# Patch sums of a vision tower dealt to four column tiles of TensorE

### What does this kernel compute?

```python
pooled = x.reshape(64, 12, 14, 16, 14, 16).sum(axis=(3, 5))
h = jnp.einsum('bcij,ce->bije', pooled, channel_weights).reshape(64, 196, 192)
h = h + attn(layernorm(h))        # q and k normalised per head, softmax, projection
h = h + experts_attn(layernorm(h))  # qkv + top-2 low-rank experts, softmax, projection
```

### What was edited?

The patch sums become two steps. Step 0s takes groups of four pixels: 16 matmuls of 392 columns (98 tokens by four pixels) with a 96 x 32 matrix, group j to the 32 columns (and PSUM partitions) j of the array, one half of the tokens to each of two banks. VectorE's new step 0r adds the four pixels of both banks (128 x 784 to 128 x 196). The new 0p is one f32 matmul of 196 columns with a 128 x 128 matrix, which adds the four tiles and spreads the 12 channels to the places they had; VectorE's 0p then copies where it reduced. 0s stands after 3q0 on TensorE, 0r after 2n on VectorE. The load of the next image waits for 0s instead of 0p.

```diff
@@ -55,14 +55,14 @@
 ORDER = {
     "pe": """
 2t0 5a0 5a1 2t1 2t2 5a2 5a3 2t3 2t4 1p0 2t5 1p1 4t0 4t1 5e0 5a4 5a5 4t2 4t3 2a0 5e1 2a1 5g 2a2 4t4 4t5 2a3
-2e0 2a4 5n 2a5 4b0 3x 4b1 2e1 4b2 3g 5m 2g 4b3 4b4 5o 3d 4b5 2n 3q0 3v0 4u0 4u1 3q1 2m 3v1 0p 4u2 2o
+2e0 2a4 5n 2a5 4b0 3x 4b1 2e1 4b2 3g 5m 2g 4b3 4b4 5o 3d 4b5 2n 3q0 0s 3v0 4u0 4u1 3q1 2m 3v1 0p 4u2 2o
 """.split(),
     "act": """
 2t0 5a0 5a1 2t2 5a2 5a3 2t4 1p0 1p1 4t0 5a4 5a5 4t2 2a0 2a1 5g 2a2 4t4 2a3 2a4 2a5 3x 3g 5m 2g 3d 1c 3q0 3v0
 4u0 4u1 3q1 2m 3v1 3c 4u2
 """.split(),
     "vec": """
-2t1 2t3 2t5 4t1 1s 4t3 1f 4t5 3l 5n 4b0 4b1 4b2 3g 4b3 4b4 4b5 5o 4k 2n 1w 1z 0p 3w 2o 3z
+2t1 2t3 2t5 4t1 1s 4t3 1f 4t5 3l 5n 4b0 4b1 4b2 3g 4b3 4b4 4b5 5o 4k 2n 0r 1w 1z 0p 3w 2o 3z
 """.split(),
     "pool": """
 2r 2v 5r 5v 4r 4v 1h 1y 3x 3y
@@ -124,7 +124,8 @@
 
         ident = sb("ident", [128, 128])
         ident16 = sb("ident16", [128, 128], BF16)
-        pool_sel = sb("pool_sel", [ROWS, 2, 128])
+        part_sel = sb("part_sel", [ROWS, 2, 32])
+        spread = sb("spread", [128, 128])
         row_of = sb("row_of", [ROWS, CG])
         cw_row = sb("cw_row", [CHAN, EMBED])
         cw_mid = sb("cw_mid", [CHAN, EMBED])
@@ -226,6 +227,8 @@
         zeroed = sem("zeroed")
 
         x_loaded = [sem(f"x_loaded{k}") for k in range(2)]
+        parts_summed = sem("parts_summed")
+        part_sums_ready = sem("part_sums_ready")
         pooled_raw = sem("pooled_raw")
         pooled_split = sem("pooled_split")
         first_proj = sem("first_proj")
@@ -354,7 +357,7 @@
 
             def steps(name, i, b, odd):
                 if name == "0q" and not (isinstance(b, int) and b + 1 >= BATCH):
-                    sp.wait_ge(pooled_raw, b)
+                    sp.wait_ge(parts_summed, b)
                     load_x(b + 1, 1 - odd)
                 if name == "5o":
                     sp.wait_ge(result_ready, b + 1)
@@ -627,15 +630,23 @@
                 k = int(name[0]) // 3
                 part = name[1]
                 n = int(name[2]) if len(name) > 2 else 0
+                if name == "0s":
+
+                    pe.wait_ge(x_loaded[odd], 96 * b + (96 if odd else 192))
+                    for s in range(2):
+                        t_banks[s].take(pe, i, [(part_sums_ready, 1, 1, 0)])
+                        for c in range(2):
+                            for j in range(4):
+                                mm = nc.tensor.matmul(bank(T0 + s)[32 * j:32 * j + 32, 0:4 * HALF], part_sel[:, c],
+                                                      x_rows[odd][:, c, s * HALF:s * HALF + HALF, 4 * j:4 * j + 4],
+                                                      start=c == 0, stop=c == 1, skip_group_check=True)
+                    mm.then_inc(parts_summed, 1)
                 if name == "0p":
 
-                    pe.wait_ge(x_loaded[odd], 96 * b + (96 if odd else 192))
+                    pe.wait_ge(part_sums_ready, b + 1)
                     t_banks[1].take(pe, i, [(pooled_split, 1, 1, 0)])
-                    for c in range(2):
-                        for w in range(0, PATCH, 2):
-                            mm = nc.tensor.matmul(bank(T1)[:, 0:2 * TOK], pool_sel[:, c], x_rows[odd][:, c, :, w:w + 2],
-                                                  start=c == 0 and w == 0, stop=c == 1 and w == PATCH - 2)
-                    mm.then_inc(pooled_raw, 1)
+                    nc.tensor.matmul(bank(T1)[:, 0:TOK], spread[:], pooled_full[:], start=True, stop=True
+                                     ).then_inc(pooled_raw, 1)
                 if part == "p" and name != "0p":
 
                     pe.wait_ge(pooled_split, b + 1)
@@ -737,6 +748,7 @@
                                                   start=c == 0, stop=c == 1)
                     mm.then_inc(projected[k], 1)
 
+            steps("0s", -1, 0, 0)
             steps("0p", -1, 0, 0)
             iterations(pe, "pe", steps, t_banks + s_pairs + a_banks)
 
@@ -749,7 +761,7 @@
                 fills[0] += 1
 
             fills = [0]
-            for ap in (cw_slots[:], cwT_slots[:], pool_sel[:], w_two[:], values[0][:],
+            for ap in (cw_slots[:], cwT_slots[:], part_sel[:], spread[:], w_two[:], values[0][:],
                        values[1][:], split[0][:], split[1][:], probs[1][:], max_parts[:], x2T[:], nothing[:]):
                 fill(ap, 0.0)
             dve.wait_ge(setup_vec, fills[0])
@@ -766,9 +778,12 @@
             nc.vector.tensor_reduce(row_of[:], ident[0:ROWS, 0:ROWS].rearrange("p (k c) -> p c k", c=CG), X, ALU.add
                                     ).then_inc(setup_vec, 1)
             dve.wait_ge(setup_vec, n)
+            for c in range(2):
+                nc.vector.tensor_copy(part_sel[:, c, CG * c:CG * c + CG], row_of[:])
             for r, _ in POOL_SLOTS:
-                for c in range(2):
-                    nc.vector.tensor_copy(pool_sel[:, c, r + CG * c:r + CG * c + CG], row_of[:])
+                for j in range(4):
+                    nc.vector.tensor_copy(spread[32 * j:32 * j + 32, r:r + CHAN],
+                                          ident[32 * j:32 * j + 32, 32 * j:32 * j + CHAN])
                 nc.vector.tensor_copy(cw_slots[:, r:r + CHAN], ident[0:CHAN, 0:CHAN])
 
             for part in range(3):
@@ -829,13 +844,19 @@
             nc.vector.scalar_tensor_tensor(out=w_one[:], in0=w_lo[:], scalar=part_mask[:, 2:3], in1=w_one[:],
                                            op0=ALU.mult, op1=ALU.add).then_inc(w_one_ready, 1)
 
+            def sum_parts(b):
+                dve.wait_ge(parts_summed, b + 1)
+                dve.wait_ge(pooled_raw, b)
+                nc.vector.tensor_reduce(pooled_full[:].rearrange("p (s t) -> p s t", s=2),
+                                        bank(T0, 2).rearrange("p (s c) -> p s c", s=2)[:, :, 0:4 * HALF].rearrange(
+                                            "p s (t w) -> p s t w", w=4), X, ALU.add).then_inc(part_sums_ready, 1)
+
             def split_pooled(b):
 
                 dve.wait_ge(pooled_raw, b + 1)
                 pool_steps.start(b)
                 raw = pooled_full[:]
-                pool_steps.link(dve, nc.vector.tensor_reduce(
-                    raw, bank(T1)[:, 0:2 * TOK].rearrange("p (t w) -> p t w", w=2), X, ALU.add))
+                pool_steps.link(dve, nc.vector.tensor_copy(raw, bank(T1)[:, 0:TOK]))
                 pool_steps.link(dve, nc.vector.tensor_copy(pooled[:], raw))
                 pool_steps.link(dve, nc.vector.tensor_tensor(pooled_rest[:], raw, pooled[:], ALU.subtract))
                 pool_steps.link(dve, nc.vector.tensor_copy(pooled[64:128], pooled_rest[64:128]))
@@ -939,12 +960,15 @@
                 rsqrt(links, rs1[:, at], var1[:, at], nt1[:, at]).then_inc(rs1_ready, 1)
                 links.end()
 
+            sum_parts(0)
             split_pooled(0)
 
             def steps(name, i, b, odd):
                 k = int(name[0]) // 3
                 part = name[1]
                 n = int(name[2]) if len(name) > 2 else 0
+                if name == "0r":
+                    sum_parts(b)
                 if name == "0p":
                     split_pooled(b)
                 if name in ("1s", "1f"):
```

### What does the profiler show before the change?

One profiled execution on the slowest core, in us unless ns is written; L12 is line 12 of the kernel. 1 busy time (PEld: TensorE's weight loads), 2 busy tenths in 40 slices (PEclk: granted clock), 3 DMA queues, 4 the chain that ended last, 5 costly groups with the idle time before them and its releaser, 6 DMA issues.

```text
span 3277.1 us, 71546 instructions
## 1 busy us (share of the span) xinstructions
PE 2877.8 (88%) x25526; PEld 2061.8 (63%) x25526; DVE 2182.8 (67%) x5200; ACT 1551.3 (47%) x2689; POOL 703.4 (21%) x777
## 2 busy tenths in 40 slices
PE   5798898898898898898898898988988988988986
PEld 3566666666666666666666666666666666666664
DVE  5567667667667666676676676676676676676674
ACT  1345445445445455455455455454454454454453
POOL 1112212212212212212212222122122122122121
PEclk8899999999999999999999999999999999999988
DMA  6212212212212212212212222222122122122000
GB/s 138 60 35 62 61 33 61 62 33 61 62 33 61 62 33 61 62 34 61 55 40 61 52 44 61 47 49 61 42 54 61 36 60 61 33 61 62 5 5 6
DMA packets 204416, 166.17 MB, mean 51 GB/s; under 512 B 18006, under 2 KB 204366, under 8 KB 204366
## 3 DMA queue, kind: packets, MB, share of 16 engines
q1 hardware_dynamic: 204366, 165.49, 22.5%
HBM read 155.81 MB, written 9.63 MB: 50 GB/s over the span
## 4 chain that ended last, share of the span: by engine, by line
PE 53%; DVE 39%; issue 7%; ACT 1%; DVEq 1%; POOL 0%; ACTq 0%; POOLq 0%
PE psum L636 20%; PE psum L681 8%; PE psum L584 7%; DVE split L861 5%; DVE split L859 4%; PE psum L684 4%; DVE smax L1013 4%; PE psum L621 3%; PE psum L606 3%; DVE x L978 3%; DVE qk_rest L850 2%; DVE heads L867 2%; PE psum L710 2%; PE psum L719 1%; DVE nt L886 1%
## 5 line engine op out<-in xcount | busy, mean ns | idle before, releaser
L636 PE MATMUL psum<-x_rows,pool_sel 96*128 96x392 f32 x2048 | 689.2, 492 | 8.7 <-DVE w_one L829 8.7
L584 PE MATMUL psum<-ident,split 98*128 98x98 bf16 x6144 | 444.4, 237 | 270.8 <-DVE heads L867 256.0
L450 ACT ACTIVATE probs<-psum 98x784 f32<-98x784 f32 x768 | 609.5, 839 | 68.9 <-PE psum L606 64.2
L433 POOL TENSOR_TENSOR split<-qk_rest,split 98x384 bf16<-98x384 f32 x256 | 235.1, 939 | 1796.2 <-DVE split L852 1796.2
L606 PE MATMUL psum<-heads 128*98 128x196 bf16 x4608 | 577.2, 255 | 43.5 <-ACT probs L450 26.3
L584 PEld LDWEIGHTS psum<-ident,split 98*128 98x128 bf16 x6144 | 401.0, 116 | 330.8 <-DVE heads L867 269.3
L636 PEld LDWEIGHTS psum<-x_rows,pool_sel 96*128 96x128 f32 x2048 | 382.7, 188 | 285.3 <-DVE w_one L829 9.0
L606 PEld LDWEIGHTS psum<-heads 128*98 128x98 bf16 x4608 | 399.2, 125 | 226.0 <-issue 128.1
L462 ACT COPY heads<-psum 128x784 bf16<-128x784 bf16 x384 | 315.7, 822 | 362.1 <-PE psum L584 362.1
L837 DVE TENSOR_REDUCE pooled_full<-psum 128x196 f32<-128x392 f32 x64 | 36.2, 566 | 661.8 <-PE psum L636 661.8
L506 ACT COPY heads<-psum 32x784 bf16<-32x784 bf16 x192 | 148.4, 803 | 613.8 <-PE psum L710 605.4
(11 more groups left out here) (141 smaller groups left out, 3348.6 us busy)
## 6 DMA issues: line engine op xcount, KB each, us to landing
x_rows<-in_x_dram SPq DMA_DIRECT2D x768, 196.0 KB, 4.1
out_dram<-result SPq DMA_DIRECT2D x64, 147.0 KB
heads<-n_L_attn_qkv_weight_dram SPq DMA_DIRECT2D x1, 432.0 KB, 4.2
heads<-in_L_ffn_W_qkv_dram SPq DMA_DIRECT2D x1, 432.0 KB, 6.0
nat_b<-in_L_ffn_B_lora_dram SPq DMA_DIRECT2D x6, 48.0 KB, 4.3
nat_proj<-_L_attn_proj_weight_dram SPq DMA_DIRECT2D x1, 144.0 KB, 4.5
nat_proj<-in_L_ffn_W_proj_dram SPq DMA_DIRECT2D x1, 144.0 KB, 4.6
nat_a<-in_L_ffn_A_dram SPq DMA_DIRECT2D x1, 96.0 KB, 6.1
```

Of the source, the lines that this page charges most:

```text
L450: nc.scalar.activation(probs[k][0:HALF, g % 2, 2 * (p % 2):2 * (p % 2) + 2, :], src, ACT.Exp, scale=SCALE).then_inc(exped[k], 1)
L584: mm = nc.tensor.transpose(to[:, at:at + HALF], split[k][:, 1 - a, s, 2 * u + h, :], ident16[0:HALF, 0:HALF])
L636: mm = nc.tensor.matmul(bank(T1)[:, 0:2 * TOK], pool_sel[:, c], x_rows[odd][:, c, :, w:w + 2], start=c == 0 and w == 0, stop=c == 1 and w ...
```

### How long did it take before?

| | |
|---|---|
| time, median of 3 runs | 3279.77 us (3279.18 to 3280.31) |
| the profiled execution's own time | 3279.03 us |
| its span, first to last instruction | 3277.1 us |
| TensorE (PE) busy | 2877.8 us, 88% |
| VectorE (DVE) busy | 2182.8 us, 67% |
| ScalarE (ACT) busy | 1551.3 us, 47% |
| GpSimd (POOL) busy | 703.4 us, 21% |
| chain that ended last | PE 53%, DVE 39%, issue 7% |
| mean granted TensorE clock | 0.923 |

### What happened to the run time?

Faster: a run takes 12.9% less time than it did.

The changed kernel takes 2856.16 us (median of 4 runs, 2856.03 to 2857.51) beside 3280.04 us for the kernel before: a ratio of 0.8708, 95% interval 0.8693 to 0.8723, or 424 us less. The profiled execution took 2856.03 us with a span of 2854.3 us.

The account below looks back on a forecast made before the run. TensorE's patch sums set the end, passed on through VectorE's tail; an earlier tail and shorter first operation save some 6.2 us a trip, 390 us over 63 trips, less a few us of setup: 2893 us, range 2850 to 2955.

Parts of the forecast that it names:

- What sets the end: Patch sums hold TensorE 10.73 us, VectorE idles 10.48 us for them, then TensorE waits 4.05 us for VectorE's tail.
- The length of the sums: 0s on TensorE: about 3.2 to 3.5 us, from the gather's 0.88 us, if the four column tiles run side by side.
- The wait for both banks: 0s on TensorE must wait for 2n's division, starting at about 1712.8 and ending near 1716.1.
- the added steps: VectorE's reduce 0r of 784 elements takes about 0.97 us; TensorE's spread matmul ends near 1721.7.
- Both engines arrive together: 1w and 1z on VectorE end near 1721.7, and the spread matmul on TensorE near 1721.7 too.
- The first stretch: From 2n's division to VectorE's tail: the tail starts near 1721.8 instead of 1727.94.
- the shorter first operation: First operation of VectorE's tail: a copy for a reduce, about 0.2 us shorter.
- the setup: Extra copies in the setup before the trips cost a few us back.
- The danger that was named: Strided 392-column tiles don't overlap: 0s takes 10.7 us, trip about 1.5 us longer, about 3375 us; slower, chance 0.03.

### Why was the prediction right?

The main cause: the four 96 x 32 column tiles stream their 392 columns at the same time, so the patch sums hold TensorE for 2.84 us in a trip instead of 10.73 us; VectorE waits for these sums, and TensorE then waits for what VectorE does with them. With the same matmuls sent to a single tile the sums took 10.69 us and the kernel 3394.41 us, more than the 3280 us before the change; with two tiles 5.46 us and 3043.84 us; with four 2.84 us and 2856.16 us.

- **What sets the end.** It was forecast that VectorE's tail (split of the sums, 3w, 2o, 3z, the first copy of the next trip) can't begin until the patch sums are done, and that TensorE then waits for that tail. So it is: of the 6.83 us by which a trip of the steady loop shrank (49.49 to 42.66), 6.39 lie between the end of 2n's division on VectorE (which frees the two shared PSUM banks) and the start of that tail; the tail kept its length but for 0.20 us, and TensorE idles 3.94 us behind it, where it idled 4.05 us. That the same work with two tiles or one lengthens the trip by a little more than it lengthens the sums (2.98 for 2.62 us, 8.54 for 7.85) shows that the sums are still on the path.
- **The length of the sums.** The forecast took 3.2 to 3.5 us from the gather of values, also four column tiles (16 records of 196 columns in 0.88 us), by doubling records and columns. It was 2.84 us. This is the term that was sized too high: scaling the whole duration scaled a fixed part with it. The three lengths measured, 10.69, 5.46 and 2.84 us for 32, 16 and 8 turns of records, lie on a line of 0.327 us a turn and about 0.23 us once. The gather fits it too: 0.88 us less 0.23 is 0.65 us for four turns of half as many columns, and four times that with the 0.23 us added once is 2.83 us. So, as far as these lengths show, each turn overlaps in full, and the ratios 10.69 / 5.46 = 1.96 and 10.69 / 2.84 = 3.76 stay below 2 and 4 by the fixed part alone. The Trainium skill ("TensorE: Matmul & The Clock Gate", section "Part 3: Packing small matmuls — row/col tiling") gives 2.38 times for three column tiles of 512 columns; these runs show more for each tile.
- **The wait for both banks, and the added steps.** 0s, the sums, was forecast to wait for 2n's division, since it takes both shared banks: in one trip of the trace after it starts 0.14 us after it, with 0.84 us of idle TensorE. VectorE's reduce of 784 elements was forecast at 0.97 us and took 0.98; the spread matmul that adds the tiles, forecast at about 0.4 us, took 0.49; the copy that replaces the old reduce takes 0.36 us for 0.57. The tail was forecast to start about 6.1 us earlier and starts 6.39 us earlier.
- **Both engines arrive together.** The forecast had VectorE's 1z and TensorE's spread end at the same time, to 0.1 us. In one trip of the trace after both end at 1709.79 us. This is why the early place of 0s and of the reduce 0r matters little: with the changed work moved to the old place, directly ahead of the step that held the old sums, the kernel took 2883.79 us, 28 us more, since the wait for 2n is saved while a wait for VectorE's reduce appears.
- **The total.** The forecast was 2893 us, the measurement 2856 us: 37 us less, and only 6 us above the lower end of the range (2850 to 2955). The first stretch accounts for 0.25 us a trip of that (6.39 for 6.14), 16 us over 63 trips. The rest of the loop became 0.23 us shorter, for which the forecast had no term, 14 us. And the forecast's own terms, 6.14 us and the 0.2 us of the shorter first operation, make 6.34 us a trip and not the 6.2 that it multiplied, 9 us. Against this stand some 6 us that the steady trips alone would have saved and that are not there (6.83 x 63 is 430 us, measured were 424), where the forecast took off a few us for the setup. The trace puts them in the first four trips, in which the stages fill: together these became 17.7 us shorter instead of 27.3. The setup cost nothing in the end: the first sums start at 44.5 us instead of 40.5 us, but VectorE's first operation on finished sums comes at 51.1 us instead of 53.5.
- **The danger that was named** was that strided reads of 392 columns would keep the tiles from overlapping, at 1.5 us more a trip and 3375 us (the forecast's own steps add up to about 1.1 us there, not 1.5). The kernel with one tile is that case: 1.71 us more a trip and 3394.41 us, 1.65 of it in the first stretch, 0.25 in the rest, 0.20 less in the tail. It was the right alternative, and only the run of the change itself could rule it out.

The Trainium skill warns in "TensorEngine Tiling (Array Packing)", section "PSUM Bottleneck", that after a fourfold gain on TensorE the copying out of PSUM may become the limit. The trace after agrees in part: VectorE, busy 78% of the span for 67% before, holds 52% of the chain that ended last, but its reduce of the tiles costs only 0.98 us of the 7.9 us that TensorE gained.

What stays open: the stretch outside the patch sums differs a little between the kernels (24.92 us after, 25.15 before, 25.41 with one tile). Trip by trip it goes with TensorE's half-speed clock, as the last part shows; why the clock falls at other moments in one kernel than in another was not tried.

### What carries over to other kernels?

A matmul with few useful output columns that streams many columns, and for which other engines wait, is worth dealing to four column tiles; here it paid in f32 and with strided reads, since the partial results are added by an engine that idles for them anyway. Size it from a matmul of the same kind in the same trace: scale the time of a turn, count the fixed part once, and take the wholly scaled duration as an upper bound. What the shorter step gives is read from the wait that stood behind it: TensorE's sums became 7.89 us shorter and a trip 6.83 us, because VectorE had idled 10.48 us for these sums, still idles 3.04 us for them, and the reduce that it was given fills 0.98 us.

### What did the runs show of the hardware?

- Column tiles that share the same 96 rows overlap almost in full: 32 f32 records of 392 columns took 10.69 us on one tile, 5.46 on two, 2.84 on four. The mean duration of one record is nearly the same in all three (495, 500 and 503 ns), so the overlap shows only in the length of the whole group, not in the mean of one.
- The weight loads hide behind the matmuls although all tiles use the same 96 rows: with one tile, 32 loads of 110 ns stand in the 10.69 us, and a turn is 0.33 us with one load in it as with four.
- TensorE's granted clock falls to half (1.2 of 2.4 GHz) while it idles behind VectorE's tail, or as it starts again, and stays there for some us of its next work. In the kernel after, in slices of 1 us (columns: slice, length, busy us and instructions of PE, PEld, DVE, ACT, POOL, granted clock, DMA share, GB/s):

```profile
1716.00:1717.00 1.00, 0.00 (x0) 0.00 (x0) 1.00 (x2) 0.50 (x1) 1.00 (x2) 1.00 0.14 30
1717.00:1718.00 1.00, 0.00 (x0) 0.00 (x0) 1.00 (x2) 0.00 (x0) 1.00 (x2) 0.77 0.00 0
1718.00:1719.00 1.00, 0.11 (x2) 0.11 (x3) 0.84 (x2) 0.00 (x0) 1.00 (x2) 0.50 0.00 0
1719.00:1720.00 1.00, 1.00 (x14) 1.00 (x14) 0.23 (x1) 0.00 (x0) 1.00 (x2) 0.50 0.00 0
...
1723.00:1724.00 1.00, 1.00 (x16) 0.73 (x18) 0.34 (x1) 1.00 (x3) 0.00 (x0) 0.50 0.00 0
1724.00:1725.00 1.00, 1.00 (x19) 0.56 (x12) 1.00 (x2) 0.31 (x1) 0.00 (x0) 0.82 0.00 0
```

  TensorE is busy again from 1718.9, and the clock is back after 1724; 16 transposes that take 0.86 us at full clock take 1.49 us there. In the next trip the idle time is as long (1757.9 to 1761.8) but the clock falls only at its end: it is 1.00 from 1760 to 1761, 0.95 in the next us, then 0.50 until after 1765. The change left this idle time in place. The part of a trip that follows the tail goes with the clock granted in the 8 us behind the tail: after the change trips of 24.68 us at 0.79 alternate with trips of 25.17 us at 0.66; before, trips of 24.9 us at 0.75 with trips of 25.4 us at 0.63; with one tile all take about 25.4 us at 0.63.
- Moving the image's load did not slow VectorE. It ran beside 3w and 3z before; now it starts earlier, beside 1w and 1z, and its end still falls beside 3w and 3z. In the same columns as above, before the change, the stretch of 1z's six copies and then that of 3z's six:

```profile
1714.20:1717.50 3.30, 3.30 (x18) 2.30 (x16) 3.22 (x7) 1.89 (x5) 2.67 (x3) 1.00 0.00 0
1731.80:1736.70 4.90, 1.08 (x8) 0.67 (x8) 4.90 (x8) 2.90 (x5) 4.90 (x7) 0.76 1.00 249
```

  The same two stretches after it:

```profile
1706.60:1709.80 3.20, 3.20 (x19) 2.21 (x18) 3.18 (x6) 1.79 (x5) 2.68 (x3) 1.00 0.89 238
1713.50:1718.40 4.90, 1.08 (x8) 0.67 (x8) 4.90 (x8) 3.00 (x5) 4.90 (x7) 0.91 0.58 121
```

  The DMA share (last column but one) went from 0.00 to 0.89 beside 1z and from 1.00 to 0.58 beside 3z, and the copies kept their time: 2.03 and 1.21 us before, 2.04 and 1.22 after in 1z, 2.41 and 2.49 us in 3z both times.
